# When the row-maximum guard of the next half block is read, transposed and sent

## The chip, the cores and the metric

One core of a Trainium2 chip runs the whole program. It has a matrix engine (TensorE, PE in the profile, with its weight loads listed as PEld), a vector engine (VectorE, DVE), a scalar engine (ScalarE, ACT), GpSimd (POOL) and the queue engine SyncE (SP). Each runs its own instructions in order; they meet at semaphores. The metric is the time of one execution on the device in microseconds, as the median of several.

## The reference, cut to what matters

The input is 2048 tokens of width 128. First comes one global attention layer with 16 heads of size 8 and a bias that depends on a softmax over three relation logits. Six local attention and feed-forward layers follow it; the change leaves them alone.

```python
attn_scores = jnp.einsum('bihd,bjhd->bhij', q, k) / scale
relation_probs = jax.nn.softmax(logits, axis=-1)
bias = jnp.einsum('bijk,hk->bhij', relation_probs, logical_bias)
attn_scores = attn_scores + gate * bias
attn_weights = jax.nn.softmax(attn_scores, axis=-1)
out = jnp.einsum('bhij,bjhd->bihd', attn_weights, v).reshape(b, s, d)
```

The softmax over the keys needs the largest score of each query and head, or some value near it, ahead of the exponential.

## The kernel before, in words

The global layer is in `attention`. The queries are cut into 16 blocks of 128, and each block into two units of 8 heads. A unit is 16 steps, one for each block of 128 keys, so that there are 32 units and 512 steps, called here by their number `jb` in the unit, 0 to 15. Four units make one pass of `body`.

In each step TensorE makes two score tiles. Tile b belongs to the present unit: queries by keys (`queries_keys`, line 529), then the relation terms (`relations`, line 537). ScalarE turns it into probabilities (line 660), and TensorE multiplies these with the values one step later (`values`, line 571). Tile a is the same product for a unit that comes 24 steps later (`LEAD`). VectorE alone reads it, and keeps the running maximum over the keys (`a_max`, line 824, or the copy in line 820 for a unit's first). The order on TensorE within a step is: queries by keys of tile a, of tile b, relations of a, relations of b, values of the step before, and then, at some steps, a small event.

The score tiles share three slots of PSUM. Because tiles a and b alternate over three slots, tile b of a step goes where tile a of the step before lay, and its first matmul waits for `a_read`, the end of that `a_max`.

The maxima reach the exponential as three more rows of the queries, the guard rows: tile b has 51 rows where tile a has 48. The way there is a chain of events. The name of an event says what TensorE puts into the one bank `psM`, and VectorE reads it in the following step (`take`, which calls `read_m`):

- `max0`, `max1`: four transposes each of the column maxima (line 586); VectorE reduces them (line 865), and after `max1` six small operations (lines 870 to 875) make the negated maximum in three bf16 parts.
- `guard`: one transpose of these (line 589); VectorE copies it to `guardT` (line 881).
- then ScalarE's queue sends `guardT` into the query rows in two DMAs (`guards`, line 698), and the first tile b of the next unit waits for them (`guard_dma`).

The events `out`, `heads` and `proj` (lines 593 to 597 on TensorE, 884 to 897 on VectorE) finish a unit's or a block's output. VectorE also computes reciprocals for the relation softmax (line 837, steps 5 to 8 and 13 to 0) and `largest` (line 829, steps 1 and 9). On SyncE's queue, one transfer writes a piece of relation probabilities to DRAM (`p_parts<-stage`, line 986), and eight read it back (`pst<-p_parts`, line 999); both come twice in a unit.

Of the kernel before, what the change touches and what calls it, by code (L numbers as in the profile page):

```python
# [388 lines left out]
def attention(nc, io, keep):  # L389


    with ExitStack() as ctx:
# [17 lines left out]
        guard = sb("guard", [P, 2, 3, HH // 2], F32)  # L410
# [52 lines left out]
        def unit_events(ul, first, last):  # L463

            ev = {}
            if not (first and ul == 0):
                ev[2] = "out"
                if ul % 2 == 0:
                    ev[4], ev[6] = "heads", "proj"
            if not (last and ul == 3):  # L470
                ev[8], ev[10], ev[12] = "max0", "max1", "guard"
            return ev

        def events_before(it, ul, step, first, last):

            n = 3 if first else 20 * it
            for w in range(ul + 1):
                e = unit_events(w, first, last)
                n = n + sum(1 for k in e if w < ul or k < step)
            return n  # L480

        def early(n):
            return isinstance(n, int) and n < FIRST

        def slot_of(kind, st):

            if st < 0:
                return st % 3
            return (2 * st + (kind == "b")) % 3
# [14 lines left out]
        def quarter(q):  # L504
            return slice(QW * q, QW * (q + 1))
# [6 lines left out]
        def windows(it, st, last):  # L512

            k, o = divmod(st, 8)
            n = it * 8 + k + EARLY
            opens = not (last and k > 0)
            closes = not (last and k > 1)
            return k, o, n, (k + EARLY) % 4, (k + EARLY) % 2, opens, closes
# [134 lines left out]
        @block.scalar  # L653
        def _(act):
            def exp_tile(b, st, first):
                act.wait_ge(b_done, b + 1)
                if not (first and st < 2):

                    act.wait_ge(pv_done, b - 1)
                act.activation(prob[:, st % 2, :], psS[:, slot_of("b", st)].rearrange("p a b -> p (a b)"), ACT.Exp)\  # L660
                   .then_inc(e_done, 1)

            def clamp(n, q, r, par):

                act.wait_ge(own_done, n // 4 + 1)
                if not (isinstance(n, int) and n < 2):
                    act.wait_ge(x_first, n - 1) if early(n - 2) else act.wait_ge(x_done, n - 1 - FIRST)
                    act.wait_ge(e2_done, n - 1)
                act.activation(top[:, r], f[:, 1, quarter(q)], ACT.Relu, bias=own[:, par, 1:2]).then_inc(u_done, 1)

            def third(n, r):

                act.wait_ge(top_done, n + 1)
                if not (isinstance(n, int) and n < 2):
                    act.wait_ge(pm_done, n - 1)
                act.activation(rec[:, r], top[:, r], ACT.Exp, scale=-1.0).then_inc(e2_done, 1)

            def pair_exp(n, r, par):

                act.wait_ge(x_first, n + 1) if early(n) else act.wait_ge(x_done, n + 1 - FIRST)  # L680
                act.activation(rel[:, r, 0], rel[:, r, 0], ACT.Exp, bias=own[:, par, 0:1])
                act.activation(rel[:, r, 1], rel[:, r, 1], ACT.Exp, bias=own[:, par, 1:2]).then_inc(re_done, 1)

            def first_part(n, r):

                act.wait_ge(pm_done, n + 1)
                if not (isinstance(n, int) and n < 2):
                    act.wait_ge(p_dma[r], n // 2 * (16 * PO))
                act.activation(stage[:, r, :, 0, :], rel[:, r], ACT.Copy).then_inc(hi_done, 1)

            def guards(read, ul):

                act.wait_ge(m_read, read)
                par, half = (ul // 2) % 2, ul % 2
                for hp in range(2):
                    r = 64 * hp + GUARD_ROW
                    dst = qst[r:r + 3, par, HH // 2 * half:HH // 2 * (half + 1), :]
                    act.dma_start(dst, guardT[12 * hp:12 * (hp + 1), :]).then_inc(guard_dma, 16)

            def body(it, first=False, last=False):  # L700
                for st in range(4 * NB):
                    k, o, n, q, r, opens, closes = windows(it, st, last)
                    par = (k + EARLY) // 4 % 2
                    exp_tile(it * (4 * NB) + st, st, first)
                    ul, jb = divmod(st, NB)
                    if jb == 13 and not (last and ul == 3):
                        guards(events_before(it, ul, 12, first, last) + 1, (ul + 1) % 4)
                    if opens and o == 0:
                        clamp(n, q, r, par)
                    if closes and o == 2:  # L710
                        first_part(n - 1, 1 - r)
                    if opens and o == 2:
                        third(n, r)
                    if opens and o == 3:
                        pair_exp(n, r, par)

            for n in range(EARLY):
                clamp(n, n % 4, n % 2, n // 4)
                third(n, n % 2)
                pair_exp(n, n % 2, n // 4)  # L720
                if n >= 1:
                    first_part(n - 1, (n - 1) % 2)
            guards(3, 0)
            body(0, first=True)
            for it in range(1, 7):
                body(it)
            body(7, last=True)

        @block.gpsimd
# [85 lines left out]
        def _(dve):  # L815
            def a_max(a, st, ul, ja):
                dve.wait_ge(a_done, a + 1)
                src, dst = psS[:, slot_of("a", st)].rearrange("p a b -> p (a b)"), colmax[:, ul % 2, :]
                if ja == 0:
                    dve.tensor_copy(dst, src).then_inc(a_read, 1)  # L820
                else:

                    dve.wait_ge(a_read, a)
                    dve.tensor_tensor(dst, src, dst, ALU.max).then_inc(a_read, 1)  # L824

            def largest(n, q, r, par):

                dve.wait_ge(u_done, n + 1)
                dve.scalar_tensor_tensor(top[:, r], f[:, 0, quarter(q)], own[:, par, 0:1], top[:, r], ALU.add, ALU.max)\
                   .then_inc(top_done, 1)  # L830
# [68 lines left out]
            def chain_before(it, ul, step, first, last):  # L899
                n = 5 if first else it * 24 + 4  # L900
                for w in range(ul + 1):
                    for s_, kd in unit_events(w, first, last).items():
                        if w < ul or s_ < step:
                            n = n + {"max1": 5, "out": 1}.get(kd, 0)
                return n

            def take(e, step, it, ul, first, last):
                if step in e:
                    read_m.half = (ul + 1) % 2
                    read_m(e[step], events_before(it, ul, step, first, last), it * 4 + ul,  # L910
                           [chain_before(it, ul, step, first, last)])

            def body(it, first=False, last=False):
                for st in range(4 * NB):
                    ul, jb = divmod(st, NB)
                    b = it * (4 * NB) + st
                    if jb == 1 and not (first and ul == 0):

                        dve.wait_ge(pv_done, b - 1)
                        dve.tensor_copy(outT[:].rearrange("p a b -> p (a b)"), psO[:, 0:2 * P]).then_inc(o_read, 1)  # L920
                    if not (last and st + LEAD >= 4 * NB):
                        al, ja = divmod(st + LEAD, NB)
                        a_max(b + LEAD, st, al, ja)
                    if jb > 0:
                        take(unit_events(ul, first, last), jb - 1, it, ul, first, last)
                    k, o, n, q, r, opens, closes = windows(it, st, last)
                    if opens and o == 1:
                        largest(n, q, r, (k + EARLY) // 4 % 2)
                    if closes and o == 0:
                        recip(n - 1, 1 - r, 3)  # L930
                    if opens and o >= 5:
                        recip(n, r, o - 5)
# [3 lines left out]
            for n in range(LEAD // 4 + LAG):  # L936
# [9 lines left out]
                for part in range(4):  # L946
                    a = 4 * (n - LAG) + part
                    if 0 <= a < LEAD:
                        ul, ja = divmod(a, NB)
# [8 lines left out]
            for it in range(1, 7):  # L958
                body(it)
# [768 lines left out]
```

## Time and profile before

| | us |
|---|---|
| median of 3 runs (lowest, highest) | 3266.47 (3260.23, 3267.79) |
| the profiled execution's own time | 3267.79 |
| its span in the trace | 3266.0 |
| busy: PE, PEld | 2988.4, 2275.8 |
| busy: DVE, ACT, POOL | 2434.7, 2034.9, 2285.9 |

The profile of the kernel before is read by its waits and its timeline. The span ran from the first to the last instruction of the program. The global layer takes the first 1480 us or so, the six local layers the rest. A step of the global layer is found in the timeline by its three PE rows, L529, L537 and L571; where L529 is split into a row with 48 and one with 51 partitions, something lies between tile a and tile b.

### The profile page before, as it was taken

To read this page: it belongs to the slowest core of one execution; us is meant where nothing else is said; L and a number is where in the kernel's file an instruction comes from. 1 tells how busy PE (TensorE), PEld (TensorE's weight loads), DVE (VectorE), ACT (ScalarE), POOL (GpSimd) and SP (SyncE) were. 2 spreads that over 40 slices of the span, in tenths; PEclk is the share of its full clock that TensorE was granted. 3 is DMA by queue.
4 is the path that set the end of the run, shared out by engine and by line. 5 is a ranking of instruction groups with operands and counts; after the bars stand their busy time and mean duration, and the time that the engine had idled before them with its cause. 6 is when DMAs were issued, how large, how long until landed. Compare 5 with 4: busy or idle time off the path is not lost.

```text
span 3266.0 us, 122555 instructions
## 1 busy us (share of the span) xinstructions
PE 2988.4 (91%) x53463; PEld 2275.8 (70%) x53463; DVE 2434.7 (75%) x3495; ACT 2034.9 (62%) x2669; POOL 2285.9 (70%) x1528
## 2 busy tenths in 40 slices
PE   4389999999999999994999999999999999999998
PEld 2267777777777777772677777777777777777776
DVE  4777777877777777644778778787877878787785
ACT  2245555555555555452677777777777777777775
POOL 1634555555454545306999999999999999999995
PEclk7599999999999999997999999999999999999999
DMA  5644444544444444404322233223223322322231
GB/s 118 102 80 83 79 83 82 89 78 82 79 89 78 87 81 83 84 5 122 83 60 67 66 82 83 58 68 97 66 66 81 83 59 68 97 65 70 64 76 44
DMA packets 253990, 251.90 MB, mean 77 GB/s; under 512 B 81999, under 2 KB 198624, under 8 KB 253328
## 3 DMA queue, kind: packets, MB, share of 16 engines
q1 hardware_dynamic: 251776, 243.67, 35.5%
q8 instruction: 423, 6.93, 1.0%
q14 instruction: 111, 0.91, 0.1%
q10 hardware_dynamic: 1680, 0.40, 0.1%
HBM read 96.22 MB, written 40.37 MB: 42 GB/s over the span
## 4 chain that ended last, share of the span: by engine, by line
PE 39%; ACT 8%; issue 5%; SPq 1%; DVE 1%; POOL 1%; DMA 0%; ACTq 0%; POOLq 0%; DVEq 0%
PE R L1232 11%; PE R L1239 10%; PE R L1342 5%; PE R L1256 5%; PE R L1330 4%; ACT kT L1361 3%; ACT sq L1373 3%; ACT kT L1366 2%; PE psB L1311 2%; PE R L1252 1%; SPq L1162 0%; PE psA L1305 0%; SPq L1643 0%; DMA v<-vs 0%; POOL rnk L1434 0%
## 5 line engine op out<-in xcount | busy, mean ns | idle before, releaser
L660 ACT ACTIVATE prob<-psS 128x1024 f32<-128x1024 f32 x512 | 524.8, 1025 | 604.7 <-PE psS L537 601.7
L824 DVE TENSOR_TENSOR colmax<-psS,colmax 128x1024 f32<-128x1024 f32 x480 | 587.3, 1224 | 316.2 <-PE psS L537 314.4
L1232 PE MATMUL R<-wqkv,xsT 128*128 128x512 f32 x1152 | 575.3, 622 | 37.1 <-ACT sq L1373 32.0
L537 PE MATMUL psS<-diag,pst 128*128 128x64 bf16 x16384 | 585.5, 195 | 16.1 <-issue 15.8
L537 PEld LDWEIGHTS psS<-diag,pst 128*128 128x128 f16 x16384 | 519.0, 99 | 76.2 <-issue 22.8
L529 PE MATMUL psS<-qst,kst 48*128 48x128 bf16 (+1 forms) x8192 | 383.0, 221 | 151.5 <-DMA pst<-p_parts 90.0
L758 POOL TENSOR_TENSOR rel<-rel,rec 128x1024 f32<-128x1024 f32 x64 | 152.0, 2375 | 514.1 <-DVE rec L837 514.1
L1361 ACT ACTIVATE kT<-R 64x1024 f32<-64x1024 f32 x192 | 195.8, 1020 | 422.7 <-PE R L1239 421.5
L529 PEld LDWEIGHTS psS<-qst,kst 48*128 48x128 bf16 (+1 forms) x8192 | 234.9, 95 | 310.3 <-issue 159.9
L1232 PEld LDWEIGHTS R<-wqkv,xsT 128*128 128x128 f32 x1152 | 197.3, 191 | 228.2 <-issue 160.4
L571 PE MATMUL psO<-prob,v 128*9 128x128 f32 x8192 | 324.5, 275 | 5.5 <-issue 5.0
L1434 POOL TENSOR_TENSOR rnq<-ssq,half 128x16 f32<-128x16 f32 x96 | 281.8, 2935 | 8.0
L1434 POOL TENSOR_TENSOR rnk<-ssq,half 128x16 f32<-128x16 f32 x96 | 281.4, 2931 | 8.0
L1586 DVE TENSOR_TENSOR ot<-R,rden 128x1024 f32<-128x1024 f32 x96 | 117.6, 1225 | 208.1 <-PE R L1342 208.1
L837 DVE RECIPROCAL rec<-tot 128x128 f32<-128x128 f32 x256 | 238.5, 938 | 0.0
L1457 POOL TENSOR_TENSOR q<-q 128x1024 f32<-128x1024 f32 x96 | 227.0, 2365 | 7.2 <-DVE q L1503 7.2
L1459 POOL TENSOR_TENSOR k<-k 128x1024 f32<-128x1024 f32 x96 | 227.5, 2370 | 0.5 <-DVE k L1503 0.5
L1281 PEld LDWEIGHTS psA<-wo,otT 128*128 128x128 f32 x1536 | 186.3, 192 | 44.4 <-issue 44.4
L571 PEld LDWEIGHTS psO<-prob,v 128*9 128x9 f32 x8192 | 173.7, 90 | 35.4 <-issue 7.8
L1256 PEld LDWEIGHTS R<-kT,qT 128*32 128x32 f32 x6144 | 162.0, 110 | 40.7 <-issue 40.7
L1342 PE MATMUL R<-v,prT 128*32 128x128 f32 x6144 | 187.6, 274 | 2.9 <-ACT prT L1349 2.9
L1452 POOL TENSOR_TENSOR pr<-pr,rnq 128x1024 f32<-128x1024 f32 x96 | 182.8, 1904 | 8.3 <-DVE pr L1514 8.3
(190 smaller groups left out, 6082.0 us busy)
## 6 DMA issues: line engine op xcount, KB each, us to landing
v<-vs SPq DMA_DIRECT2D x576, 128.0 KB, 2.4
pst<-p_parts SPq DMA_DIRECT2D x512, 128.0 KB, 4.9
p_parts<-stage SPq DMA_DIRECT2D x64, 512.0 KB, 3.0
v<-vs SPq DMA_DIRECT2D x384, 64.0 KB, 2.0
wqkv<-in_L_ffn_Wqkv SPq DMA_DIRECT2D x18, 512.0 KB
q_stack<-qpart SPq DMA_DIRECT2D x6, 512.0 KB
qst<-q_stack SPq DMA_DIRECT2D x32, 96.0 KB, 5.5
wo<-in_L_ffn_Wo SPq DMA_DIRECT2D x6, 512.0 KB
```

The lines of the kernel that those rows point to most:

```text
L529: pe.matmul(dst[:, hp, P * p:P * (p + 1)], kst[r, pair, P * jb:P * (jb + 1)], qst[r, par, pair, :], start=(p == 0), stop=False, skip_group ...
L537: last = pe.matmul(o, pst[:, par, g, P * jb:P * (jb + 1)], diag[:, par, g, h0:h0 + HH // 2, :], start=False, stop=(g == NG - 1), skip_grou ...
L571: last = pe.matmul(psO[32 * c:32 * c + HD + 1, P * s:P * (s + 1)], v9[:, jb, HH * half + hl, :], prob[:, jb % 2, col:col + P], start=(jb = ...
L660: act.activation(prob[:, st % 2, :], psS[:, slot_of("b", st)].rearrange("p a b -> p (a b)"), ACT.Exp)\
L824: dve.tensor_tensor(dst, src, dst, ALU.max).then_inc(a_read, 1)
L837: dve.reciprocal(rec[:, r, cols], tot[:, r, cols]).then_inc(rr_done, 1)
L1232: last = pe.matmul(R[slot[kind, n]][:, c, :], xsT[:, n % 3, :], w[:, INNER * which + 512 * c:INNER * which + 512 * (c + 1)], start=True, s ...
L1239: last = pe.transpose(o[:, P * i:P * (i + 1)], src[:, P * i:P * (i + 1)], ident[:])
L1256: last = pe.matmul(o[WIN * w:WIN * (w + 1), P * i:P * (i + 1)], qT[:, par, i, WIN * w:WIN * (w + 1)], kT[:, par, i, :, WIN * w:WIN * (w + 2)],
L1342: last = pe.matmul(o[WIN * w:WIN * (w + 1), P * i:P * (i + 1)], prT[:, i, WIN * w:WIN * (w + 1)], v2[:, par, w, :, i, :], start=True, stop ...
L1361: act.activation(kT[r, par, :, hp, WIN:WIN + P], keys[r], ACT.Copy)
L1434: pool.tensor_tensor(dst, ssq[:, i, :], half1[:], ALU.pow).then_inc(m[done], 1)
```

## The change

Three edits. The events `max1` and `guard` come one step earlier in a unit (9 and 11, where they were 10 and 12). ScalarE's `guards` comes after the exponential of step 12 instead of 13. And in VectorE's step the reading of any event stands ahead of `a_max` instead of behind it. No instruction is added or removed.

```diff
             if not (last and ul == 3):
-                ev[8], ev[10], ev[12] = "max0", "max1", "guard"
+                ev[8], ev[9], ev[11] = "max0", "max1", "guard"
             return ev
...
-                    if jb == 13 and not (last and ul == 3):
-                        guards(events_before(it, ul, 12, first, last) + 1, (ul + 1) % 4)
+                    if jb == 12 and not (last and ul == 3):
+                        guards(events_before(it, ul, 11, first, last) + 1, (ul + 1) % 4)
...
+                    if jb > 0:
+                        take(unit_events(ul, first, last), jb - 1, it, ul, first, last)
                     if not (last and st + LEAD >= 4 * NB):
                         al, ja = divmod(st + LEAD, NB)
                         a_max(b + LEAD, st, al, ja)
-                    if jb > 0:
-                        take(unit_events(ul, first, last), jb - 1, it, ul, first, last)
```

On TensorE, from the event `max0` at the end of step 8, before (L586 with `colmax` is `max0` and then `max1`, L589 is `guard`):

```order
L586 MATMUL psM<-ident,colmax 128x128 x4
L529 MATMUL psS<-qst,kst 128x128 x16
L537 MATMUL psS<-diag,pst 128x4x16 x32
L571 MATMUL psO<-prob,v 9x128 x8
L529 MATMUL psS<-qst,kst 128x128 x16
L537 MATMUL psS<-diag,pst 128x4x16 x32
L571 MATMUL psO<-prob,v 9x128 x8
L586 MATMUL psM<-ident,colmax 128x128 x4
```

and in the changed kernel, from the same place:

```order
L586 MATMUL psM<-ident,colmax 128x128 x4
L529 MATMUL psS<-qst,kst 128x128 x16
L537 MATMUL psS<-diag,pst 128x4x16 x32
L571 MATMUL psO<-prob,v 9x128 x8
L586 MATMUL psM<-ident,colmax 128x128 x4
```

The transposes of `max1` moved from behind step 10 to behind step 9; in the same way L589 moved from behind step 12 to behind step 11.

On VectorE, from the reciprocal of step 8 to the copy into `guardT`, before:

```order
L837 RECIPROCAL rec<-tot 128x128
L824 TENSOR_TENSOR colmax<-psS,colmax 128x1024
L865 TENSOR_REDUCE rmax<-psM 128x4
L829 SCALAR_TENSOR_TENSOR top<-f,own,top 128x512
L824 TENSOR_TENSOR colmax<-psS,colmax 128x1024 x2
L865 TENSOR_REDUCE rmax<-psM 128x4
L870 TENSOR_SCALAR grest<-rmax 128x8
L871 CAST gpart<-grest 128x8
L872 TENSOR_TENSOR grest<-grest,gpart 128x8
L873 CAST gpart<-grest 128x8
L874 TENSOR_TENSOR gpart<-grest,gpart 128x8
```

and in the changed kernel:

```order
L837 RECIPROCAL rec<-tot 128x128
L865 TENSOR_REDUCE rmax<-psM 128x4
L824 TENSOR_TENSOR colmax<-psS,colmax 128x1024
L829 SCALAR_TENSOR_TENSOR top<-f,own,top 128x512
L865 TENSOR_REDUCE rmax<-psM 128x4
L870 TENSOR_SCALAR grest<-rmax 128x8
L871 CAST gpart<-grest 128x8
L872 TENSOR_TENSOR grest<-grest,gpart 128x8
L873 CAST gpart<-grest 128x8
L874 TENSOR_TENSOR gpart<-grest,gpart 128x8
```

The first reduction moved ahead of the maximum of step 9 (L824), and the second with its chain moved from behind the maximum of step 11 to ahead of that of step 10, right behind `largest` (L829).

## Rows read from the trace of the kernel before

**Rows 1.** Busy time by stretch: us, each engine's busy time, PE clock, DMA share, GB/s.

```profile
100.00:1400.00 1300.00, 1178.98 (x31202) 914.61 (x31202) 983.40 (x1200) 691.62 (x785) 642.13 (x340) 0.97 0.48 84
```

**Rows 2.** Waits of PE from 186 to 1480: total us, times, longest us.

```profile
PE psS L529 <- DMA qst<-guardT: 31.8, 25, 2.8
PE psS L537 <- issue: 15.8, 18, 1.7
PE psS L529 <- DVE colmax L824: 15.4, 38, 0.4
```

**Rows 3.** Timeline, the first tile b: start, us, what, and the idle time before it.

```profile
180.72 0.61 PE L529 MATMUL psS<-qst,kst 51*128 51x128 bf16 x8 [5.62 <-DMA qst<-guardT]
```

**Rows 4.** Timeline, the end of one step 13 to 0: guard copy, both queues, and the wait.

```profile
421.42 3.85 SPq L999 DMA_DIRECT2D pst<-p_parts  x8
...
422.66 0.27 DVE L881 CAST guardT<-psM 24x128 bf16<-24x128 f32 x1
...
422.96 1.50 ACTq L698 DMA_DIRECT2D qst<-guardT  x2
...
427.02 0.40 PE L529 MATMUL psS<-qst,kst 48*128 48x128 bf16 x8
...
430.19 0.40 PE L529 MATMUL psS<-qst,kst 51*128 51x128 bf16 x8 [2.78 <-DMA qst<-guardT]
...
433.12 1.04 PE L529 MATMUL psS<-qst,kst 48*128 48x128 bf16 x16
```

**Rows 5.** Timeline, a step without an event, from 404.16 on.

```profile
404.16 0.76 PE L529 MATMUL psS<-qst,kst 48*128 48x128 bf16 x16
...
405.54 1.23 DVE L824 TENSOR_TENSOR colmax<-psS,colmax 128x1024 f32<-128x1024 f32 x1 [0.21 <-PE psS L537]
...
406.00 1.02 ACT L660 ACTIVATE prob<-psS 128x1024 f32<-128x1024 f32 x1 [1.26 <-PE psS L537]
...
406.45 0.77 PE L529 MATMUL psS<-qst,kst 48*128 48x128 bf16 x16
```

**Rows 6.** Timeline at other unit ends, first tile b.

```profile
715.95 0.40 PE L529 MATMUL psS<-qst,kst 51*128 51x128 bf16 x8 [2.32 <-DMA qst<-guardT]
...
759.95 0.40 PE L529 MATMUL psS<-qst,kst 51*128 51x128 bf16 x8 [2.83 <-DMA qst<-guardT]
```

**Rows 7.** Busy time by stretch, as in rows 1, behind two of those waits.

```profile
430.00:435.00 5.00, 4.81 (x102) 3.90 (x103) 2.56 (x4) 1.63 (x2) 1.44 (x1) 0.66 0.46 45
...
758.00:763.00 5.00, 3.05 (x87) 2.44 (x88) 2.05 (x3) 1.58 (x2) 0.00 (x0) 1.00 0.34 44
```

**Rows 8.** Timeline, the chain of `max1` in step 12 and the step after.

```profile
417.41 0.68 DVE L865 TENSOR_REDUCE rmax<-psM 128x4 f32<-128x512 f32 x1
...
419.24 1.22 DVE L824 TENSOR_TENSOR colmax<-psS,colmax 128x1024 f32<-128x1024 f32 x1
...
420.51 0.40 PE L529 MATMUL psS<-qst,kst 51*128 51x128 bf16 x8 [0.43 <-DVE colmax L824]
```

**Rows 9.** Timeline, step 9 behind the event `max0`.

```profile
408.74 0.65 PE L586 MATMUL psM<-ident,colmax 128*128 128x128 f32 x4
...
409.33 0.62 PE L529 MATMUL psS<-qst,kst 48*128 48x128 bf16 x16
...
410.56 1.23 DVE L824 TENSOR_TENSOR colmax<-psS,colmax 128x1024 f32<-128x1024 f32 x1 [0.65 <-PE psS L537]
...
411.48 0.76 PE L529 MATMUL psS<-qst,kst 48*128 48x128 bf16 x16
411.70 0.68 DVE L865 TENSOR_REDUCE rmax<-psM 128x4 f32<-128x512 f32 x1
...
412.30 0.74 DVE L829 SCALAR_TENSOR_TENSOR top<-f,own,top 128x512 f32<-128x512 f32 x1
```

**Rows 10.** Timeline, the first and the last gap of PE in a step 10.

```profile
206.42 0.35 PE L537 MATMUL psS<-diag,pst 128*128 128x64 bf16 x6 [0.54 <-issue]
...
1363.36 0.28 PE L571 MATMUL psO<-prob,v 128*9 128x128 f32 x1 [0.34 <-issue]
```

## The prediction: where the time goes

> **What bounds the kernel now.** I read the busy time by stretch first. In the global layer TensorE is busy 1179 of 1300 us and VectorE 983 [rows 1]: TensorE sets the pace, and whatever makes it stand still is time. The change touches nothing outside that layer, so the local layers keep their time. The second view is the list of TensorE's waits from 186 us on [rows 2]. Three kinds matter: 31.8 us in 25 waits for the DMA that brings the guard rows, 15.4 us in 38 waits for VectorE's `a_max`, and gaps put down to issue (15.8 us on L537 alone), which the change does not remove. The timeline then shows the DMA wait at the end of a unit [rows 4]: the two DMAs are issued at 422.96, tile b of step 0 could begin at 427.41 (430.19 less the wait of 2.78), the data is there at 430.19. So the DMA has a cover of 4.45 us and took 7.23. What stands in its way can be seen too: eight reads of relation probabilities were issued from 421.42 on, 1.5 us ahead of it.
>
> A step without an event is 2.29 us long (404.16 to 406.45). Counted from its start S, `a_max` starts at S+1.38 and the exponential at S+1.84, which takes 1.02 [rows 5]. Tile b starts at S+0.39 (427.02 to 427.41) [rows 4].
>
> **Part 1, the guard leaves a step earlier.** TensorE transposes the guard behind step 11, VectorE copies it at the start of step 12, and ScalarE issues the DMAs behind the exponential of step 12, at S+1.84+1.02, about S+2.87. Four steps of 2.29 later tile b of step 0 wants them, at S+9.16+0.39 = S+9.55. The cover is 6.68 us instead of 4.45, so 2.23 more. ScalarE has nothing but exponentials in steps 12 and 13, so nobody new is held up; the issue takes 1.50 us of its queue [rows 4], as now in step 13. With the landing times as they are, waits of 2.23 us and less vanish. Four are longer, the shortest 2.32 and the longest 2.83 [rows 6], with 2.44 and 2.78 between; they leave 0.09, 0.60, 0.21 and 0.55, together 1.5 us. Gain: 31.8 - 1.5 = 30.3 us. The wait of 5.62 us at the very first tile b [rows 3] stays, since the guard of unit 0 goes its own way ahead of the loop.
>
> The row shows a 3 KB DMA that took 7.23 us, issued behind the burst of eight. The Trainium skill ("DMA: Bandwidth & Descriptors", section "Queues, rings and completion order") says that the increment of a DMA's semaphore lands only behind all earlier writes of the same DMA engine, whichever queue they came from. The trace agrees as far as the place of the issue goes. By that rule the guard, issued now about 1 us ahead of the burst, would land much sooner and the 1.5 us that I leave would vanish too; my sum does not use it.
>
> **Part 2, the clock.** Behind five of those waits the granted clock of TensorE falls to its half (1.2 instead of 2.4 GHz) for a stretch: PEclk is 0.66 over 5 us at the first of the five, so 3.4 us at half speed; behind the longest wait, at 760, it stays 1.00 [rows 7]. In the unit shown, from tile b of step 0 to the next step takes 2.93 us (430.19 to 433.12) [rows 4], where a step leaves 1.90 (2.29 - 0.39), so 1.0 is lost there, and at most half of 3.4, 1.7 us, in all. I take 1.3 each. Without the waits ahead of them these should go: 6.5 us (bounds 5 and 8.5; zero if something else brings the low clock).
>
> **Part 3, VectorE in steps 9 to 11.** This is the cost. There is no slack between an `a_max` and the tile b behind it: in the unit shown, `a_max` starts at 419.24 and tile b at 420.51, 1.27 us later [rows 8], and S+1.38+1.27 = S+2.65 is just where the next step's tile b stands, S+2.29+0.39 = S+2.68. So every delay of an `a_max` becomes a wait of TensorE, unless an event of TensorE lies between.
> Before, the chain of `max1` (1.83 us, 417.41 to 419.24) ran behind the `a_max` of step 11 and held up that of step 12: 0.43 us for TensorE [rows 8], in 30 units 12.9 of the 15.4 us in [rows 2]. It goes.
> Now it runs ahead of the `a_max` of step 10. Step 9 starts at 409.33, its `a_max` at 410.56 (1.23 behind S, as the event before leaves less of the first part), and `largest` follows. Net durations from start to start are 1.14 (410.56 to 411.70) for `a_max` and 0.60 for the reduction; `largest` takes 0.66 likewise. Behind `a_max` at 410.56, `largest` runs 411.70 to 412.36. TensorE ends step 9 at 411.48, transposes `max1` in 0.59 us (as `max0`, 408.74 to 409.33) [rows 9], and starts step 10 at 412.07. The chain starts at 412.36 and ends at 414.19, `a_max` could have started at 412.07+1.23 = 413.30. Tile b of step 11 can start at 414.19+1.27 = 415.46; it would be due at 412.07+2.15+0.39 = 414.61 (the step behind an event is 2.15 long, 409.33 to 411.48). Wait: 0.85 us.
> Whether all of this is paid depends on the issue gaps. In 14 of the 30 units TensorE has a gap in step 10, on average about 0.9 us; the first and last are [rows 10], some with a second piece. Where TensorE is late for that, VectorE's chain is hidden. I keep 16 units at 0.85 and 2 us from the 14: 15.6 us, against 12.9 before: +2.7. Bounds: nothing hidden, 30 times 0.85 = 25.5, +12.6; or, where a gap of step 9 lets VectorE catch up and the chain starts 0.16 sooner, about 12, so -1.
>
> **Part 4, the other reads ahead of `a_max`.** The reduction of `max0` now comes between the reciprocal of step 8 and the `a_max` of step 9, where VectorE was idle for 0.65 us [rows 9]; it is 0.60 net, so this just fits. `out`, `heads` and `proj` are as short, and the same idle time at the start of the step takes them: `a_max` cannot start ahead of S+1.23, their transposes are done near S+0.1. The copy of the guard leaves step 13 with its reciprocal for step 12, which has none. I put all at zero; without that cover 0.1 to 0.2 us a unit, 3 to 6 us. `max1` waits for the reduction of `max0`, over by 411.2, ahead of 411.48. What is late next at step 0 is `a_max` again, by next to nothing (S+2.65 against S+2.68).
>
> **The sum.** -30.3 - 6.5 + 2.7 = -34.1 us. From the profiled execution's 3267.79 that gives 3233.7; this execution is the slowest of the three and 1.3 us over the median, so I say 3234.
>
> **Rivals.**
> A, the chain costs its whole price: 0.85 us in all 30 units, and the stall beside the issue gaps brings the low clock there instead of at step 0. For it: the low clock came behind a wait of 2.78 us and not behind one of 2.83 [rows 4, 6, 7], so the length of one wait does not decide it alone. Against: the issue gaps, up to 1.7 us long [rows 2], brought none. Part 2 gives nothing then, part 3 costs 12.6: -30.3 + 12.6 = -18, 3250. Between this and the forecast lies the case in which only one of both holds, 3240 to 3244.
> B, no change: the guard's landing hangs on the burst of reads, or on the write ahead of it, and not on its issue; leaving earlier, it lands when it landed. For it: 7.23 us is long for so little data. Against: 25 waits stand for 29 unit ends, of all lengths up to 2.8 us [rows 2], which a landing that is tied to the burst would not give. Gain of parts 1 and 2 zero, +2.7: 3270; with half of the gain, 3252. The Trainium skill's rule on semaphore increments speaks for this only as long as the guard is issued behind the burst.
> C, slower: VectorE's reads stand ahead of `a_max`, and an engine works in order. If TensorE's transposes were done no sooner than tile a of the same step, each read would hold up `a_max` by its own length: 0.60 + 1.83 + 0.2 for the guard, 0.42 for `out` and 0.2 for the rest are 3.2 us a unit, 98 us in 30 units against 12.9 now, +85. Less the 37 us gained, 3267.8 + 48 = 3316. It decides from 1.2 us more waiting a unit on. Against: the transposes come ahead of the step's 48 matmuls of tile a, by 1.2 us in [rows 9].
>
> **How the numbers follow.** Forecast 0.72 (own range 3226 to 3243), A 0.12, B 0.11, C 0.05. A measurement of this kernel tells 0.3%, about 10 us, from no change. Forecast and A are faster, B's half case too: 0.89. Same: 0.07, B. Slower: 0.04. The range reaches down for the bounds of parts 1 to 3 (-30.3 - 1.5 - 8.5 - 1 = -41) and up over A and B's half case: 3226 to 3252.
>
> **What would show it.** In the profile of the changed kernel: waits for `qst<-guardT` fall to the first 5.6 us and under 3 more; the timeline has the DMAs of L698 about 6.7 us ahead of tile b in step 0; PEclk stays 1.00 from 434 to 1380; the wait of tile b on L824 sits in step 11, at 0.7 to 0.9 us or hidden by a gap, and is gone from step 13, with 14 to 28 us in all; VectorE's operations keep their durations. I am wrong if the DMA wait remains above 10 us, if `a_max` is late in steps 3, 5, 7 or 9, or if the issue gaps grow.

## The result: slower by 2.3%

| | median us | runs | ratio to before, 95% interval |
|---|---|---|---|
| before | 3263.36 | 4 | |
| changed kernel | 3337.77 (3334.17 to 3342.46) | 4 | 1.0228 (1.0207 to 1.0248) |

The forecast was 3234, with a range of 3226 to 3252. The prediction's other side, rival C, gave 3316, with a mechanism that the trace does not bear out. The waits of TensorE in the changed kernel, from 186 us to the end of the global layer (total us, times, longest us), answer [rows 2]:

```profile
PE psS L529 <- DVE colmax L824: 80.7, 38, 4.9
PE psS L537 <- issue: 17.2, 21, 1.8
PE psO L571 <- issue: 10.8, 11, 2.4
PE psS L529 <- issue: 7.5, 10, 2.0
```

The DMA wait for the guard is gone from the list: 31.8 us in 25 waits were there before. In its place the wait for `a_max` went from 15.4 to 80.7 us, still in 38 waits, with a longest of 4.9 us where it had been 0.4. The stretch that answers [rows 1] shows TensorE less busy than 1179 of 1300 us, and a lower clock than 0.97:

```profile
100.00:1400.00 1300.00, 1139.78 (x29353) 882.51 (x29354) 1009.48 (x1144) 656.25 (x748) 620.29 (x330) 0.94 0.46 80
```

VectorE is busier, 1009 us against 983, though it has no more to do. The timeline of steps 9 to 11 says with what:

```profile
415.22 1.20 DVE L829 SCALAR_TENSOR_TENSOR top<-f,own,top 128x512 f32<-128x512 f32 x1
...
416.35 0.68 DVE L865 TENSOR_REDUCE rmax<-psM 128x4 f32<-128x512 f32 x1
416.50 2.36 POOL L509 TENSOR_TENSOR rel<-f,top 128x1024 f32<-128x1024 f32 x1 [0.63 <-DVE top L829]
417.06 1.83 DVE L870 TENSOR_SCALAR grest<-rmax 128x8 f32<-128x8 f32 x1
...
418.92 0.17 DVE L871 CAST gpart<-grest 128x8 bf16<-128x8 f32 x1
419.13 0.17 DVE L872 TENSOR_TENSOR grest<-grest,gpart 128x8 f32<-128x8 f32 x1
...
419.33 0.17 DVE L873 CAST gpart<-grest 128x8 bf16<-128x8 f32 x1
419.33 2.15 POOL L764 TENSOR_TENSOR stage<-rel,stage 128x1024 f16<-128x1024 f32 x1 [0.47 <-ACT stage L689]
419.53 1.97 DVE L874 TENSOR_TENSOR gpart<-grest,gpart 128x8 bf16<-128x8 f32 x1
421.53 0.18 DVE L875 CAST guard<-gpart 128x24 f32<-128x24 bf16 x1
421.63 1.21 DVE L824 TENSOR_TENSOR colmax<-psS,colmax 128x1024 f32<-128x1024 f32 x1
...
422.90 0.61 PE L529 MATMUL psS<-qst,kst 51*128 51x128 bf16 x8 [4.00 <-DVE colmax L824]
```

L870 works on 8 elements per partition and takes 1.83 us. It ends (418.89) with GpSimd's L509 (418.86). L874 takes 1.97 us and ends (421.50) with GpSimd's L764 (421.48). The `max1` chain is 4.6 us long from 417.06 to 421.63 instead of 1.1; `a_max` of step 10 waits behind it, and TensorE 4.00 us behind that. The chain follows `largest` (L829) directly here, and it is the end of `largest` that releases GpSimd's L509: the collision is built into the new order. Over the whole program the median of L870 is 1824 ns; in the kernel before it was 172, and none of its 32 was longer than 179 (duration in ns: min, median, max):

```profile
L870 DVE TENSOR_SCALAR grest<-rmax x32: 171/1824/1833, 169.5 to 1512.1; 128x8 f32<-128x8 f32 x32
```

Behind the long wait TensorE works at the low clock:

```profile
421.00:428.00 7.00, 5.10 (x83) 3.87 (x84) 3.31 (x5) 2.24 (x3) 0.79 (x2) 0.52 0.52 133
```

In the kernel before, the same chain stood in a gap of GpSimd. Its timeline there, in the unit of [rows 8]:

```profile
415.44 2.15 POOL L764 TENSOR_TENSOR stage<-rel,stage 128x1024 f16<-128x1024 f32 x1
419.06 1.27 POOL L750 TENSOR_TENSOR tot<-rel 128x512 f32<-128x512 f32 x1 [1.46 <-ACT rel L682]
```

L764 ends at 417.59, and the first operation of the chain that has its source in SBUF, L870, starts at 418.13; the chain is over at 419.24, as GpSimd starts again.

The Trainium skill ("SBUF — State Buffer", section "Who interferes with whom") has this as a rule: VectorE and GpSimd share one pair of SBUF ports, taken for the whole instruction. A copy, cast or `tensor_scalar` from SBUF to SBUF can need it, and a VectorE operation with two SBUF inputs needs its read side; the later one blocks until the earlier ends. The trace agrees: 1.83 and 1.97 us for operations of 0.17, each up to the end of GpSimd's.

### The profile page after: what moved, and what is told of

Read it like the earlier page. It is cut to its first block, busy times and chain, and to the rows that moved or that the text cites. A ratio compares the mean times of both kernels' runs of the same rounds, so it can differ in the third digit from the quotient of the medians.

```text
span 3330.9 us, 122555 instructions
## 1 busy us (share of the span) xinstructions
PE 3012.5 (90%) x53463; PEld 2294.2 (69%) x53463; DVE 2510.2 (75%) x3495; ACT 2033.4 (61%) x2669; POOL 2283.5 (69%) x1528
## 3 DMA queue, kind: packets, MB, share of 16 engines
q8 instruction: 423, 6.93, 1.0%
## 4 chain that ended last, share of the span: by engine, by line
PE 38%; ACT 8%; issue 4%; DVE 1%; POOL 1%; ACTq 0%; DVEq 0%; POOLq 0%
PE R L1232 11%; PE R L1239 9%; PE R L1342 5%; PE R L1256 5%; PE R L1330 4%; ACT kT L1361 3%; ACT sq L1373 3%; ACT kT L1366 2%; PE psB L1311 2%; PE R L1252 1%; PE psA L1305 0%; DVE ssq L1535 0%; DVE k L1501 0%; POOL kn L1443 0%; DVE mx L1510 0%
## 5 line engine op out<-in xcount | busy, mean ns | idle before, releaser
L824 DVE TENSOR_TENSOR colmax<-psS,colmax 128x1024 f32<-128x1024 f32 x480 | 587.2, 1223 | 286.2 <-PE psS L537 282.5
L537 PE MATMUL psS<-diag,pst 128*128 128x64 bf16 x16384 | 599.0, 196 | 17.3 <-issue 17.2
L1232 PE MATMUL R<-wqkv,xsT 128*128 128x512 f32 x1152 | 573.1, 620 | 36.8 <-ACT sq L1373 31.4
L537 PEld LDWEIGHTS psS<-diag,pst 128*128 128x128 f16 x16384 | 531.6, 100 | 80.2 <-issue 28.8
L529 PE MATMUL psS<-qst,kst 48*128 48x128 bf16 (+1 forms) x8192 | 387.1, 223 | 186.3 <-DMA pst<-p_parts 88.6
L758 POOL TENSOR_TENSOR rel<-rel,rec 128x1024 f32<-128x1024 f32 x64 | 151.9, 2373 | 503.1 <-DVE rec L837 503.1
L529 PEld LDWEIGHTS psS<-qst,kst 48*128 48x128 bf16 (+1 forms) x8192 | 240.9, 96 | 340.5 <-issue 166.0
L571 PE MATMUL psO<-prob,v 128*9 128x128 f32 x8192 | 333.7, 280 | 11.5 <-issue 10.8
L571 PEld LDWEIGHTS psO<-prob,v 128*9 128x9 f32 x8192 | 176.0, 91 | 46.4 <-issue 16.5
L1256 PE MATMUL R<-kT,qT 128*32 128x128 f32 x6144 | 187.9, 274 | 0.0
```

Source lines behind the costliest of these rows:

```text
L529: pe.matmul(dst[:, hp, P * p:P * (p + 1)], kst[r, pair, P * jb:P * (jb + 1)], qst[r, par, pair, :], start=(p == 0), stop=False, skip_group ...
L537: last = pe.matmul(o, pst[:, par, g, P * jb:P * (jb + 1)], diag[:, par, g, h0:h0 + HH // 2, :], start=False, stop=(g == NG - 1), skip_grou ...
L571: last = pe.matmul(psO[32 * c:32 * c + HD + 1, P * s:P * (s + 1)], v9[:, jb, HH * half + hl, :], prob[:, jb % 2, col:col + P], start=(jb = ...
L1232: last = pe.matmul(R[slot[kind, n]][:, c, :], xsT[:, n % 3, :], w[:, INNER * which + 512 * c:INNER * which + 512 * (c + 1)], start=True, s ...
L1256: last = pe.matmul(o[WIN * w:WIN * (w + 1), P * i:P * (i + 1)], qT[:, par, i, WIN * w:WIN * (w + 1)], kT[:, par, i, :, WIN * w:WIN * (w + 2)],
```

## The experiments

Two theories stood after the trace. The port theory: VectorE's small SBUF operations wait for GpSimd's long ones. The order theory: it is the place of the chain ahead of `a_max` that costs the time, by its plain length and the low clock. The ratios below are to the kernel before on the same chip, which took 3262.07 us on one and 3271.59 us on the other.

**GpSimd's instructions made short.** The changed kernel with:

```diff
-                args_of(pool, n, q, r).then_inc(x_done, 1)
+                if n < EARLY:
+                    args_of(pool, n, q, r).then_inc(x_done, 1)
+                    return
+                s8 = slice(QW * q, QW * q + 8)
+                pool.tensor_tensor(rel[:, r, :, 0:8], f[:, :, s8], top[:, r, 0:8].unsqueeze(1).broadcast_to([P, 2, 8]),
+                                   ALU.subtract).then_inc(x_done, 1)
```

and `low_part` cut to 8 columns in the same way. This kernel leaves the other columns out, so it computes less than the others.

> The changed kernel, with GpSimd's differences of the relation softmax (rel<-f,top and stage<-rel,stage) done on 8 of 512 columns from the loop on; the rest of these two is left out. Port theory: VectorE's small operations of the max1 chain read SBUF through what GpSimd holds while one of its 2.4 us instructions runs; with short ones L870 falls from a median of 1824 to 172 ns, TensorE's wait on L824 falls from 80.7 to 15 to 28 us, and the time to 3228 to 3245. Order theory: the chain's place ahead of a_max alone costs the time (or the low clock in step 11 does); the time stays within 10 us of 3338.

Measured: 3256.92 us, ratio 0.9975 (0.9955 to 0.9996). All operations of the chain are short again, here by duration in ns (min, median, max):

```profile
L878 DVE TENSOR_SCALAR grest<-rmax x32: 171/171/173, 168.0 to 1425.1; 128x8 f32<-128x8 f32 x32
...
L882 DVE TENSOR_TENSOR gpart<-grest,gpart x32: 166/168/168, 168.8 to 1425.9; 128x8 bf16<-128x8 f32 x32
```

TensorE's wait on `a_max` is 30.0 us, not quite in the range given, and the time is 81 us under the changed kernel. The order theory falls. But 3257 is also 12 us over the top of the range of the port theory.

**The chain taken out of SBUF.** The changed kernel, all work done, with:

```diff
-                        link(dve.tensor_scalar(grest[:, 0, :], rmax[:], -1.0, None, ALU.mult))
-                        link(dve.tensor_copy(gpart[:, 0, :], grest[:, 0, :]))
-                        link(dve.tensor_tensor(grest[:, 1, :], grest[:, 0, :], gpart[:, 0, :], ALU.subtract))
...
+                        g0, g1, g2 = psM[:, 256:264], psM[:, 264:272], psM[:, 272:280]
+                        link(dve.tensor_scalar(g0, rmax[:], -1.0, None, ALU.mult))
+                        link(dve.tensor_copy(gpart[:, 0, :], g0))
+                        link(dve.tensor_tensor(g1, g0, gpart[:, 0, :], ALU.subtract))
...
```

> The changed kernel, with the intermediate results of the max1 chain in free columns of psM instead of SBUF, and the last copy as a reduction over one element; all work is done, in the same order. Port theory: no operation of the chain has two SBUF operands or a copy from SBUF to SBUF, so none waits for GpSimd; each takes under 0.25 us, TensorE's wait on L824 is 15 to 30 us, the time 3230 to 3248. Order theory: unchanged, 3328 to 3348.

Measured: 3259.5 us, ratio 0.9990 (0.9971 to 1.0008). The timeline has the chain under the same GpSimd instruction as in the changed kernel:

```profile
416.41 2.36 POOL L509 TENSOR_TENSOR rel<-f,top 128x1024 f32<-128x1024 f32 x1 [0.63 <-DVE top L829]
416.96 0.17 DVE L871 TENSOR_SCALAR psM<-rmax 128x8 f32<-128x8 f32 x1
...
417.17 0.17 DVE L872 CAST gpart<-psM 128x8 bf16<-128x8 f32 x1
...
417.37 0.17 DVE L873 TENSOR_TENSOR psM<-psM,gpart 128x8 f32<-128x8 f32 x1
...
417.77 0.17 DVE L875 TENSOR_TENSOR gpart<-psM,gpart 128x8 bf16<-128x8 f32 x1
417.98 0.18 DVE L876 TENSOR_REDUCE guard<-gpart 128x24 f32<-128x24 bf16 x1
```

GpSimd is busy from 416.41 to 418.77, and VectorE's operations take 0.17 us all the same, because none of them reads two tensors in SBUF or copies from SBUF to SBUF. The last one does go from SBUF to SBUF, but as a reduction over one element, and it is not held up either. This is the port theory's cleanest proof: same order, same work, same length of GpSimd's instructions, 78 us less. The waits are now:

```profile
PE psS L529 <- DVE colmax L824: 23.8, 35, 1.3
PE psS L537 <- issue: 22.4, 26, 1.9
PE psS L529 <- issue: 12.1, 11, 2.9
PE psO L571 <- issue: 9.9, 12, 2.2
```

23.8 us for `a_max` is what the prediction's part 3 said for the chain's plain length (14 to 28). Yet the kernel is no faster than before, and 12 us over the range that the port theory gave: the issue gaps have grown, from 26.1 us (15.8 on L537, 5.0 on L571, 4.8 on L529 and 0.5 on L586) to 45.8 with a fourth row of 1.4. That was a second thing to explain.

**Each half of the change alone.** First VectorE's reads back behind `a_max`, with the events and DMAs early:

```diff
-                    if jb > 0:
-                        take(unit_events(ul, first, last), jb - 1, it, ul, first, last)
                     if not (last and st + LEAD >= 4 * NB):
                         al, ja = divmod(st + LEAD, NB)
                         a_max(b + LEAD, st, al, ja)
+                    if jb > 0:
+                        take(unit_events(ul, first, last), jb - 1, it, ul, first, last)
```

> The changed kernel with VectorE's reads behind a_max again; the events max1 and guard and the DMAs stay a step early. Order theory: the reads ahead of a_max were the fault, so 3230 to 3250. Port theory: the chain, now behind the a_max of step 10, still meets GpSimd's rel<-f,top or stage<-rel,stage (2.4 and 2.15 us) and holds up the a_max of step 11; L870 or a later one is 0.8 to 2 us longer than 172 ns, and the time is 3260 to 3330.

Measured: 3339.57 us, ratio 1.0224 (1.0203 to 1.0245), as slow as the whole change and 10 us over the port theory's range. The timeline shows L874 caught by the next of GpSimd's instructions, 1.99 us up to 425.71, where L764 ends at 425.69:

```profile
422.90 0.17 DVE L870 TENSOR_SCALAR grest<-rmax 128x8 f32<-128x8 f32 x1
...
423.56 2.13 POOL L764 TENSOR_TENSOR stage<-rel,stage 128x1024 f16<-128x1024 f32 x1 [1.29 <-ACT stage L689]
...
423.72 1.99 DVE L874 TENSOR_TENSOR gpart<-grest,gpart 128x8 bf16<-128x8 f32 x1
...
426.07 0.27 PE L589 MATMUL psM<-ident,guard 128*24 128x128 f32 x1 [1.75 <-DVE guard L875]
```

Here TensorE waits with the guard's transpose (48.8 us in all), and with that of `max1` for the reduction of `max0` (20.4 us), because the event came early and the read did not. The 48.8 us are the collision, about 1.8 us in each of 28 units; the 20.4 us are the plain order.

Then the reads ahead of `a_max` alone (the last hunk of the change applied to the kernel before, and no other).

> The kernel before with VectorE's reads ahead of a_max, and nothing else of the change: events 8, 10 and 12, DMAs behind the exponential of step 13. Port theory: the max1 chain now starts in step 11 while GpSimd runs rel<-f,top and then stage<-rel,stage, one of its SBUF operations waits for the latter's end, about 2.4 us late; TensorE's wait on L824 is 50 to 80 us, in step 12, and the DMA wait of about 30 us stays: 3300 to 3345. Order theory (only the plain length of the chain, 1.83 us, counts): 0.3 to 0.4 us more a unit, 3265 to 3280.

Measured: 3355.07 us, ratio 1.0269 (1.0243 to 1.0295), worse than the whole change and 10 us over the range. TensorE waits 74.3 us on L824, and this time it is the first cast that is held up:

```profile
L871 DVE CAST gpart<-grest x32: 170/2132/2144, 171.5 to 1529.3; 128x8 bf16<-128x8 f32 x32
```

One number was a miss: the DMA wait fell to 8.1 us, where about 30 were expected to stay. The chain's delay moved the burst of reads against the guard's issue (in one unit the guard left 2.9 us behind the start of the burst, 439.90 against 437.05, where it was 1.5 before), and the landing got shorter; this was not tried by itself.

So either half alone costs as much as both, and each mainly by the same collision at another place.

**Only the guard's copy and DMAs early.** The kernel before, with `max0` and `max1` untouched:

```diff
+                    if jb == 13:
+                        take(unit_events(ul, first, last), jb - 1, it, ul, first, last)
                     if not (last and st + LEAD >= 4 * NB):
                         al, ja = divmod(st + LEAD, NB)
                         a_max(b + LEAD, st, al, ja)
-                    if jb > 0:
+                    if jb > 0 and jb != 13:
                         take(unit_events(ul, first, last), jb - 1, it, ul, first, last)
...
-                    if jb == 13 and not (last and ul == 3):
+                    if jb == 12 and not (last and ul == 3):
                         guards(events_before(it, ul, 12, first, last) + 1, (ul + 1) % 4)
```

> The kernel before, with VectorE's copy of the guard ahead of the a_max of step 13 and ScalarE's DMAs behind the exponential of step 12; max0 and max1 stay where they were, events 8, 10 and 12. Both theories: the chain keeps its quiet place, the DMAs leave about 2.2 us sooner, the waits for qst<-guardT fall from 31.8 to under 4 us, the low clock at step 0 goes, the wait of 0.43 us in step 13 stays: 3225 to 3237. If instead the landing is tied to the burst of reads, 3260 to 3266.

Measured: 3251.06 us, ratio 0.9962 (0.9945 to 0.9979). Faster, but by 11 us (7 to 18 by the interval) where some 30 were expected. The waits:

```profile
PE psS L537 <- issue: 26.7, 28, 2.1
PE psS L529 <- DVE colmax L824: 15.3, 38, 0.4
PE psO L571 <- issue: 11.3, 13, 1.6
PE psS L529 <- issue: 9.9, 11, 1.5
...
PE psM L586 <- issue: 0.6, 1, 0.6
```

No DMA wait is left behind the first tile b, and the wait on `a_max` is where it was. The issue gaps are 48.5 us instead of 26.1: of the 31.8 us freed, 22.4 came back as gaps. Sorted by step, they came back mainly in one place. In steps 9 to 11 there were 28 gaps of 22.4 us in all before and are 27 of 25.2 now; in steps 0 to 2, just behind the place of the DMA wait, there were 5 of 3.6 us and are 26 of 23.4. The timeline shows one of them: this is the end of the unit at which the kernel before waited 2.44 us for the guard and had no gap behind it.

```profile
262.68 0.85 PE L529 MATMUL psS<-qst,kst 48*128 48x128 bf16 x16
...
265.06 0.76 PE L529 MATMUL psS<-qst,kst 48*128 48x128 bf16 x16
...
266.79 0.61 PE L571 MATMUL psO<-prob,v 128*9 128x128 f32 x13
...
268.47 0.39 PE L571 MATMUL psO<-prob,v 128*9 128x128 f32 x3 [1.07 <-issue]
```

Step 0 runs through (its two halves of L529 merged into one row), and a step later TensorE stands still for 1.07 us in the middle of its matmuls, with all operands there.

**What the gaps and the slow guard have in common.** The reads `pst<-p_parts`, cut to 64 of 512 columns, once in the kernel with only the guard early and once in the kernel before:

```diff
-                        sp.dma_start(pst[w:w + G, par, :, quarter(q)], there).then_inc(pst_dma[par][q], 16)
+                        if n < 8:
+                            sp.dma_start(pst[w:w + G, par, :, quarter(q)], there).then_inc(pst_dma[par][q], 16)
+                        else:
+                            sp.dma_start(pst[w:w + G, par, :, QW * q:QW * q + 64], there[:, :, 0:64])\
+                              .then_inc(pst_dma[par][q], 16)
```

> As e4_guard_early_only, with the eight reads pst<-p_parts cut to 64 of 512 columns from the ninth burst on; the rest of the relation probabilities is left stale. Fetch theory: TensorE's issue gaps are instruction fetches slowed by these reads, so they fall from 48 us to under 15 and the time to 3210 to 3225. If the gaps belong to the instruction stream alone, they stay over 35 us and the time within 10 us of e4.

> The kernel before, with the same cut of the reads (rest stale). If the guard's landing of up to 7.2 us is due to the burst, it lands in about 2.6 to 3.5 us, inside the cover of 4.45, and the waits for qst<-guardT from 186 us on fall from 31.8 to under 5 us; with smaller issue gaps the time is 3210 to 3225, equal to e7. If the landing does not depend on the burst, the waits stay and the time is over 3245.

Measured, with two runs of each: 3200.26 us, ratio 0.9789 (0.9757 to 0.9821), and 3196.73 us, ratio 0.9778 (0.9746 to 0.9810). Both kernels leave out most of the reads, so this is a measure of what the burst costs and no version to use. In the kernel before, the waits from 186 us on are:

```profile
PE psS L529 <- DVE colmax L824: 15.3, 38, 0.4
PE psS L529 <- issue: 1.8, 1, 1.8
...
PE psS L537 <- issue: 0.5, 1, 0.5
```

With the bytes of the burst the DMA wait (31.8 us) is gone, and of the issue gaps (26.1 us) 2.3 are left; in the kernel with only the guard early 0.7 of 48.5 are left. So the burst is what makes the guard land late, and also what makes the gaps. They may be fetches of TensorE's instructions that the burst slows down: the page of the profile lists a DMA queue of kind instruction, with 6.93 MB. The runs do not show this; they show only that the gaps depend on the burst. With the short burst, moving the guard gains nothing (3200 against 3197): its gain exists only beside the full burst. Both kernels came in 10 us or more under the given range, which had left up to 15 us of gaps and 5 us of waits; most of these did not stay.

**A version that beats both.** The kernel with only the guard early, and the chain with three operations waiting for each other instead of five:

```diff
-                        link(dve.tensor_scalar(grest[:, 0, :], rmax[:], -1.0, None, ALU.mult))
-                        link(dve.tensor_copy(gpart[:, 0, :], grest[:, 0, :]))
-                        link(dve.tensor_tensor(grest[:, 1, :], grest[:, 0, :], gpart[:, 0, :], ALU.subtract))
+                        link(dve.tensor_scalar(gpart[:, 0, :], rmax[:], -1.0, None, ALU.mult))
+                        link(dve.scalar_tensor_tensor(grest[:, 1, :], rmax[:], -1.0, gpart[:, 0, :], ALU.mult, ALU.subtract))
...
-                        link(dve.tensor_tensor(gpart[:, 2, :], grest[:, 1, :], gpart[:, 1, :], ALU.subtract))
...
+                        dve.tensor_tensor(guard[:, :, 2, :], grest[:, 1, :].rearrange("p (hp pair) -> p hp pair", hp=2),
+                                          gpart[:, 1, :].rearrange("p (hp pair) -> p hp pair", hp=2),
+                                          ALU.subtract).then_inc(guard_in, 1)
```

> As e4_guard_early_only, with the max1 chain shortened: the negated maximum is not stored by itself and the third part goes straight into the guard tile, so three instead of five operations wait for each other. If the 0.43 us in step 13 is the length of the chain, as the forecast had it, it falls below 0.15 us and the time to 4 to 10 us under e4 (3241 to 3247). If issue gaps fill every place that becomes free, 0 to 4 us under e4.

Measured: 3247.93 us, ratio 0.9926 (0.9898 to 0.9954), against 0.9962 for the one without. The wait on `a_max` fell as the forecast's reading had it:

```profile
PE psS L529 <- DVE colmax L824: 2.4, 8, 0.3
```

That is 12.9 us less, the very number of part 3. How much of it arrives in the time the two intervals do not settle: they overlap, and they are ratios to the kernel before on two different chips.

## Why the prediction was wrong

**The sum against the traces.** The loop, from the first to the last matmul of L571, took 72.8 us more. The DMA wait gave 31.8 back (30.3 forecast). The wait on L824 rose by 65.3 (2.7 forecast), the issue gaps by 10.5 (0 forecast), and the matmuls, more of them at the low clock, took 28.9 us more (a gain of 6.5 forecast).

**What bounds the kernel, and part 1.** Right in its mechanism. The cover became about 6.7 us (in the kernel with only the guard early, 420.86 to 427.6), and the waits for the guard went from 31.8 to 0, without the 1.5 us left for long landings. There the guard was issued 0.3 us ahead of the burst (420.86 against 421.19), not 1. The rule of the Trainium skill that the prediction cites ("DMA: Bandwidth & Descriptors", section "Queues, rings and completion order") let the guard land sooner there. That fits, though no run separates it from the burst's plain load.

**The term that missed in the sum: what stands behind the DMA wait.** I took the whole 30.3 us as gain and the issue gaps as fixed. This was a failed step too: the gaps stood as something "which the change does not remove", and no term let them grow, though the prediction named their growth as a sign of being wrong. They are not fixed. In the trace with only the guard early, they went from 26.1 to 48.5 us, and nearly all of the rise stands in steps 0 to 2, where the DMA wait had been. That TensorE had caught up there during the wait on whatever it is short of is my reading of this place; the runs do not show what it was short of. The early DMAs themselves are not needed for it: with only the reads early they stayed in step 13, the DMA wait fell to 8.1 us all the same, and the gaps rose to 46.2 us, with 21.5 of them in steps 15 and 0. With only the guard early the loop is 12.3 us shorter: 31.8 of waits less, 22.4 of gaps more, 2.9 of matmul time less. So the true gain of parts 1 and 2 is 11 to 12 us, a third of the 36.8 that I had.

**Part 2, the clock.** In the kernel with only the guard early the low clock at step 0 went, but it was not all gain: it came back at two places behind issue gaps of 2.12 us (841.8) and 1.65 us (903.4), with PEclk at 0.70 and 0.66 over the 5 us from 841 and from 903. Matmul time in the loop fell by 2.9 us, where 5 to 8.5 were given. In the changed kernel the low clock came back behind the new waits, in far more places. From the first to the last matmul of L571 the loop took 1289 us before and 1362 after (line, count, durations in ns, first and last start in us):

```profile
L571 PE MATMUL psO<-prob,v x8192: 269/273/421, 182.8 to 1544.9; 128*9 128x128 f32 x200
```

(before, 185.6 to 1474.9). Busy time in just these stretches, first before, then after, in the columns of [rows 1]:

```profile
185.60:1474.90 1289.30, 1213.22 (x32484) 938.89 (x32482) 943.78 (x1174) 711.49 (x796) 591.84 (x315) 0.99 0.45 77
182.80:1544.90 1362.10, 1242.12 (x32486) 960.05 (x32482) 1019.24 (x1174) 710.92 (x796) 591.28 (x315) 0.96 0.42 73
```

The same matmuls keep TensorE busy 28.9 us longer (1242.12 - 1213.22), at a mean PEclk of 0.96 instead of 0.99. The rest of the 72.8 us is idle time: 65.3 more for L824 (80.7 - 15.4) and 10.5 more of issue gaps (36.6 - 26.1, with 1.1 on L586), less the 31.8 of the DMA wait.

**Part 3, VectorE in steps 9 to 11: the step that failed.** The forecast took the chain's length of 1.83 us from [rows 8] and moved it to another place as if it were a property of the chain. It was a property of the place: GpSimd was idle there. "VectorE's operations keep their durations" was the premise, and L870 went from 0.17 to 1.82 us (medians). The place of the wait was right: the 30 waits of step 13 (13.0 us) went, and 30 came in step 11, but with 78.3 us, 2.6 a unit instead of at most 0.85. So the term of +2.7 us measured +65.3. With the chain in PSUM, the wait on L824 was 23.8 us in all, inside the 14 to 28 given; with it in SBUF, 80.7. The sign was visible in the trace of before: L829, the one large operation of VectorE with several SBUF inputs, took 0.74 us in [rows 9] and 1.14 on average, up to 3.46, and I used the short one:

```profile
L829 DVE SCALAR_TENSOR_TENSOR top<-f,own,top x64: 742/744/3461, 84.8 to 1341.3; 128x512 f32<-128x512 f32 x64
```

GpSimd's rows stood in the timeline between those that I read, and I counted VectorE's neighbours only as its own queue.

**Part 4** held where it says that `out`, `heads`, `proj` and the copy of the guard cost nothing: the other eight waits on L824, seven at step 0 and one at step 8, are the same as before, 2.4 us in all. These reads have their source in PSUM. The reduction of `max0` pulled forward, though, makes `largest` start earlier and meet GpSimd's L758 (1.20 us in the changed kernel's timeline above; its median went from 0.74 to 1.30 us), a small cost of the same kind.

**The rivals.** C came nearest in size by another mechanism: it held the plain lengths of all reads against `a_max`, but only the chain's does harm, and by GpSimd. A's low clock in step 11 is there, as a consequence. B is refuted by the changed kernel and by the one with only the guard early, as neither waits for the guard in the loop. None of the cases had GpSimd in it, so the 4% for slower were too few, and the range, made of the bounds of the terms that I saw, could not hold it.

## What to carry to other kernels

A short operation's duration from a trace holds for its neighbourhood: before moving VectorE work on SBUF operands, lay GpSimd's instructions beside the new place, and if they overlap, add up to the whole length of each of GpSimd's instructions that a dependent chain can meet, or keep the operands in PSUM. A wait that is removed may have been cover for something else: count the gaps put down to issue around it and look whether units without the wait have more of them, before the whole wait is taken as gain. And when two transfers compete, look at the big one first: here the burst of reads costs 31.8 us of waiting for the small transfer and 23.8 us of TensorE's gaps, and moving the small one gained 11.

## What the runs showed of the hardware

- A VectorE operation on 8 elements per partition in SBUF took up to 2.14 us instead of 0.17 while GpSimd ran a `tensor_tensor` on SBUF, and in the timelines above it ended within 0.05 us of it. It happened to a `tensor_scalar` (L870), to casts (L871, L873) and to a `tensor_tensor` with two SBUF inputs (L874). It did not happen to the same operations with a source or target in PSUM, nor to a reduction from SBUF to SBUF (0.17 and 0.18 us under the same GpSimd instruction).
- TensorE's issue gaps depend on what the DMA queues carry: 26.1 us with the full reads, 2.3 with an eighth of their bytes, in the kernel before.
- Two 3 KB DMAs issued 1.5 us behind a 1 MB burst landed 7.2 us after their issue in the unit of [rows 4]; with an eighth of the burst no unit end waited for them.
